# The first FFN of two blocks computed inside the attention of the last two blocks

### Which function is being tuned?

```python
x = x + ln(attention(ln(x)))                    # causal, 16 heads of 16, bf16
x = x + ln(fwht(silu(h @ W1.T) * (h @ W3.T)) @ W2.T)   # h = ln(x); 1024 hidden, f32
x = x + ln(h @ (Wr + Wc) + bias)                # 256 x 256 decay matrix
x = x + ln(sum_e w[e] * ((silu(h @ Wg[e]) * (h @ Wu[e])) @ Wd[e]))   # 8 experts of 256
```

### What does the change do?

- The first FFN of blocks 0 and 1 (16 of 32 units) becomes fillers in steps 8 to 15: `fg` (gate, 4 matmuls), `fu` (up, 4 matmuls), `fd` (down, 12 matmuls for half the hidden columns and half the outputs), all into `misc`.
- The gate's silu is `0.5 g (tanh(g/2) + 1)`: ScalarE takes the tanh, VectorE multiplies it with the gate straight from PSUM, ScalarE copies the up product with a factor 0.5, GpSimd multiplies both. ScalarE rounds the product to the high part, GpSimd subtracts for the low part. ScalarE copies the first half of a block's `fd`, VectorE adds the second.
- The preparation of W1, W3, W2 and of the decay matrix moves from steps 3 to 13 to steps 0 to 6. Layernorm and transpose of blocks 0, 1 and 2 for the FFN come in steps 6 to 14 (before, only block 0, in step 14).
- Stage 2 keeps 16 first-FFN units. When the last block's residual is done, block 0's chain starts with priority. Expert units of a block wait in the plan until that block's transposed input, and its router weights, have been issued. The load and split of six expert weights moves ahead, to every second unit from unit 5.

```diff
-NU0 = NB * C0
+NE = 2
+NU0 = (NB - NE) * C0
...
+def early_ffn():
...
+    def unit(b, c, s, i):
+        places.setdefault(s, []).extend([(i, ("fg", b, c)), (i + 1, ("fu", b, c)), (i + 7, ("fh", b, c))])
+
+    def down(b, half, s, i):
+        places.setdefault(s, []).extend([(i + 2 * c, ("fd", b, half, c)) for c in range(KC)])
+
+    for c, (s, i) in enumerate(((8, 15), (9, 5), (9, 14), (10, 4), (10, 13), (11, 5), (11, 13), (12, 17))):
+        unit(0, c, s, i)
+    down(0, 0, 10, 15)
+    down(0, 1, 12, 26)
+    for c, (s, i) in enumerate(((13, 4), (13, 11), (13, 18), (14, 3), (14, 9), (14, 18), (15, 4), (15, 11))):
+        unit(1, c, s, i)
+    down(1, 0, 14, 11)
+    down(1, 1, 15, 20)
...
-        if s == 3:
-            at(1, ("decay",))
-        if s in (5, 6, 7, 9):
-            at(2, ("prep13", (5, 6, 7, 9).index(s)))
-        if s in (10, 12):
-            at(2, ("hadamard", (s - 10) // 2))
...
+        if s == 0:
+            at(7, ("decay",))
+        if s in (1, 2, 3, 4):
+            at(1, ("prep13", s - 1))
+        if s in (5, 6):
+            at(3, ("hadamard", s - 5))
...
-    SPLITS = {C0 + 4 * e: ("split_gu", e) for e in range(E - 2)}
+    SPLITS = {5 + 2 * e: ("split_gu", e) for e in range(E - 2)}
...
+            if kind == "gate":
+                urgent = [slot + 1, after_ffn(0) + mixing(0) + before_experts(0)]
+                chains.insert(0, urgent)
+                chains.append([slot + 12, after_ffn(1)])
...
+        b, u = divmod(n - NU0, UB)
+        while 0 <= b < NB and (u == 0 and ("x3T", b) not in plan or u == 1 and ("rows", b, 0) not in plan):
+            run_slot()
...
+            if kind == "fu":
+                pool.wait_ge(S["misc_drained"], misc_no[it] + 1)
+                g.tensor_tensor(early_u[:], early_g, early_u[:], ALU.mult).then_inc(S["early_h"], 1)
+            elif kind == "fh":
+                pool.wait_ge(S["early_hi"], n + 1)
+                hi, lo = early_hid[c % len(early_hid)]
+                g.tensor_tensor(lo[:], early_u[:], hi[:].bitcast(F32), ALU.subtract).then_inc(S["early_lo"], 1)
...
+                elif kind == "fg":
+                    dve.wait_ge(S["early_tanh"], early_no[("fu",) + it[1:]] + 1)
+                    nc.vector.scalar_tensor_tensor(out=early_g, in0=early_t, scalar=1.0, in1=misc,
+                                                   op0=ALU.add, op1=ALU.mult).then_inc(S["misc_drained"], 1)
+                elif kind == "fd" and it[2] == 1:
...
+                    nc.vector.tensor_tensor(early_y[b][:, c, :], misc, early_y[b][:, c, :], ALU.add
+                                            ).then_inc(S["misc_drained"], 1)
...
+                elif kind == "fg":
...
+                    nc.scalar.activation(early_t, misc, ACT.Tanh, scale=0.5).then_inc(S["early_tanh"], 1)
+                elif kind == "fu":
...
+                    nc.scalar.activation(early_u[:], misc, ACT.Copy, scale=0.5).then_inc(S["misc_drained"], 1)
...
+                elif kind in ("fg", "fu"):
...
+                    for c in range(KC):
+                        whi, wlo = (w[:, c, P * u:P * (u + 1)] for w in w13[kind == "fu"])
+                        mm(misc, whi, XE[:, c, :], start=(c == 0), stop=False)
+                        m = mm(misc, wlo, XE[:, c, :], start=False, stop=(c == KC - 1))
+                    m.then_inc(S["misc_full"], 1)
+                elif kind == "fd":
...
+                    for j, (hi, lo) in enumerate(early_hid):
+                        whi, wlo = (w[:, first + j, P * c:P * (c + 1)] for w in w2)
+                        mm(misc, whi, hi[:], start=(j == 0), stop=False)
+                        mm(misc, whi, lo[:], start=False, stop=False)
+                        m = mm(misc, wlo, hi[:], start=False, stop=(j == len(early_hid) - 1))
```

More of the change, by code:

```diff
@@ L46 @@
 C0 = H0 // P
+EARLY_GAP = 328
 E = 8
@@ L95, in exp_tiles @@
             for h in range(R // hs) for kt in range(TB * qb + TB) for pr in range(h, h + hs // 2)]
+def early_ffn():
+    places = {}
+    def unit(b, c, s, i):
[10 more added lines that the diff above has]
+    down(1, 1, 15, 20)
+    return places
 def attention_plan():
@@ L125, in attention_plan @@
     later = []
+    early = early_ffn()
     issue_maxima(2)
@@ L148, in attention_plan @@
             at(8, ("ln_stats", ("post", qb - 1)))
-            at(10, ("ln_apply", ("post", qb - 1)), ("x1", qb - 1))
+            at(11, ("ln_apply", ("post", qb - 1)), ("x1", qb - 1))
         if qb + 1 < NB:
@@ L164, in attention_plan @@
             at(4, ln(3)[1])
-        if s == 3:
-            at(1, ("decay",))
-        if s in (5, 6, 7, 9):
-            at(2, ("prep13", (5, 6, 7, 9).index(s)))
-        if s in (10, 12):
-            at(2, ("hadamard", (s - 10) // 2))
-        if s in (11, 13):
-            at(5, ("w2T", (s - 11) // 2, 0))
-            at(9, ("w2T", (s - 11) // 2, 1))
+        if s == 0:
[4 more added lines that the diff above has]
+            at(3, ("hadamard", s - 5))
+            at(12, ("w2T", s - 5, 0))
+            at(15, ("w2T", s - 5, 1))
+        if s == 6:
+            at(1, ("ln_stats", ("ffn", 0)))
+            at(5, ("ln_apply", ("ffn", 0)))
+        if s == 7:
+            at(4, ("x1T", 0))
+        if s == 9:
+            at(8, ("ln_stats", ("ffn", 1)))
+            at(12, ("ln_apply", ("ffn", 1)))
+        if s == 12:
+            at(22, ("x1T", 1))
+        if s == 13:
+            at(20, ("ln_stats", ("ffn", 2)))
+            at(24, ("ln_apply", ("ffn", 2)))
         if s == 14:
-            at(6, ("ln_stats", ("ffn", 0)))
-            at(8, ("ln_apply", ("ffn", 0)))
-            at(11, ("x1T", 0))
+            at(27, ("x1T", 2))
+        for i, it in early.get(s, ()):
+            at(i, it)
         for i in range(n):
@@ L212, in ffn_plan @@
     STATS = 2
-    APPLY = 3
+    APPLY = 2
     SPLIT = 2
-    WEIGHTS = 3
+    WEIGHTS = 2
     VECTOR_COST = {"lsf": 18, "lsm": 18, "lsd": 30, "lse": 18, "lsz": 18, "lfm": 13, "lfe": 13, "add": 11,
@@ L219, in ffn_plan @@
     VECTOR_SLOT = 22
-    NEXT_ROUTE = 5
-    FIRST_ROUTE = 19
-    SPLITS = {C0 + 4 * e: ("split_gu", e) for e in range(E - 2)}
+    NEXT_ROUTE = (NU0 + 1, NU0 + UB, NU0 + 2 * UB - 1)
+    SPLITS = {5 + 2 * e: ("split_gu", e) for e in range(E - 2)}
     SPLITS.update({NU0: ("split_dn", 0), NU0 + 3: ("split_dn", 1), NU0 + 5: ("split_gu", E - 2),
@@ L229, in ffn_plan @@
     holder = None
+    urgent = None
     def after_ffn(b):
-        return [([("evac", b)], 1), ([("yT", b)], 1), ([("ls", ("f", b))], STATS),
-                ([("lf", ("f", b))], 1), ([("add", ("f", b))], 1)]
+        return ([([("evac", b)], 1)] if b >= NE else []) + [
+            ([("yT", b)], 1), ([("ls", ("f", b))], STATS), ([("lf", ("f", b))], 1), ([("add", ("f", b))], 1)]
     def mixing(b):
@@ L255, in run_slot @@
     def run_slot():
-        nonlocal slot, holder
+        nonlocal slot, holder, urgent
         load = 0
@@ L261, in run_slot @@
             if slot < ch[0] or kind in TAKE and holder not in (None, ch):
+                continue
+            if kind == "yT" and ch[1][0][0][0][1] > 1 and urgent in chains:
                 continue
@@ L277, in run_slot @@
         slot += 1
-    chains.append([1, [([it], 1) for it in LAST_BLOCK] + [([("gate",)], 1)] + rows(1)])
+    chains.append([1, [([it], 1) for it in LAST_BLOCK] + [([("gate",)], 1)] + rows(NB - 1)])
     for n in range(NU + 2):
[L281 to L285, removed]
+        b, u = divmod(n - NU0, UB)
+        while 0 <= b < NB and (u == 0 and ("x3T", b) not in plan or u == 1 and ("rows", b, 0) not in plan):
+            run_slot()
+        if n in NEXT_ROUTE:
+            b = NEXT_ROUTE.index(n) + 1
+            chains.insert(0, [slot, mixing(b) + before_experts(b)])
         if NU0 + UB < n < NU and (n - NU0) % UB == 1:
@@ L296, in ffn_plan @@
             if k < NU0 and k % C0 == C0 - 1:
[L297 to L301, removed]
+                b = NE + k // C0
+                parts = after_ffn(b)
+                chains.append([0, parts[0:1]])
+                chains.append([slot + (0 if b < NB - 1 else 12), parts[1:]])
             elif k >= NU0 and (k - NU0) % UB == UB - 1:
@@ L323, in sandwich_kernel @@
     exp_no = index_of(plan1, ("exp",))
-    misc_no = index_of(plan1 + LAST_BLOCK, ("xT", "qkv", "kT", "qT", "qmT", "oT", "aT", "y", "w2T", "x1T"))
+    misc_no = index_of(plan1 + LAST_BLOCK, ("xT", "qkv", "kT", "qT", "qmT", "oT", "aT", "y", "w2T", "x1T",
+                                             "fg", "fu", "fd"))
+    early_no = index_of(plan1, ("fu",))
     pv_no = index_of(plan1, ("pv",))
@@ L439, in sandwich_kernel @@
         rsum = sb(r2, "rsum", [P, TB, R], F32)
+        XE = sb(r2, "early_x", [P, KC, B], F32R)
+        early_u = sb(r2, "early_u", [P, B], F32)
+        early_hid = [[sb(r2, f"early_hid{j}_{i}", [P, B], F32R) for i in range(2)] for j in range(C0 // 2)]
+        sb(r2, "early_gap", [P, EARLY_GAP], F32)
```

(95 more changed lines are left out.)

### What does the profiler show before the change?

The page is one execution under the profiler, slowest core; times in us unless marked ns, Lnnn a source line. Parts: engine busy times, 40 slices in busy tenths (PEclk is TensorE's granted clock), DMA queues, the critical chain, the costliest instruction groups (busy, mean ns, idle before and its releaser), DMA issues.

```text
span 924.5 us, 13795 instructions
## 1 busy us (share of the span) xinstructions
PE 754.1 (82%) x5252; PEld 473.9 (51%) x5252; DVE 625.2 (68%) x1150; ACT 516.7 (56%) x727; POOL 399.2 (43%) x445
## 2 busy tenths in 40 slices
PE   1577777677877677877788998899989999999994
PEld 0333333232322222222236876688778778778883
DVE  7788797989979989898606556667764574452211
ACT  1356587657877667777893644445534433443322
POOL 4103577108810313000003665467567666756763
PEclk9889799989979989899999998999999999999998
DMA  3001100100010000100000010031111011011000
GB/s 102 23 2 24 46 1 10 61 1 1 24 24 25 1 1 1 46 1 1 1 1 1 24 46 23 0 138 46 46 47 46 23 46 46 23 47 46 23 0 23
DMA packets 20785, 25.30 MB, mean 27 GB/s; under 512 B 3280, under 2 KB 19152, under 8 KB 19696
## 3 DMA queue, kind: packets, MB, share of 16 engines
q1 hardware_dynamic: 20720, 24.43, 8.4%
HBM read 20.17 MB, written 2.16 MB: 24 GB/s over the span
## 4 chain that ended last, share of the span: by engine, by line
PE 45%; DVE 33%; ACT 12%; issue 6%; POOL 3%; DMA 0%; ACTq 0%; POOLq 0%; DVEq 0%
DVE pmax L751 20%; ACT pexp L830 7%; PE pair L1453 5%; PE pair L1455 5%; PE pair L1454 5%; PE pair L1416 3%; PE pair L1418 3%; PE pair L1417 3%; PE pair L956 3%; PE pair L938 3%; PE pair L1447 2%; PE pair L1448 2%; PE tail L976 2%; PE tail L1486 1%; DVE dtmp L701 1%
## 5 line engine op out<-in xcount | busy, mean ns | idle before, releaser
L751 DVE TENSOR_REDUCE pmax<-pair 128x2 f32<-128x1024 f32 (+3 forms) x320 | 325.8, 1060 | 49.8 <-PE pair L938 31.6
L830 ACT ACTIVATE pexp<-pair 128x1024 bf16<-128x1024 f32 (+3 forms) x320 | 278.4, 897 | 94.3 <-PE pair L962 56.7
L1290 DVE TENSOR_TENSOR act<-act,pair 128x512 f32<-128x512 f32 x96 | 65.8, 686 | 186.4 <-ACT act L1203 186.2
L1134 POOL TENSOR_TENSOR hid<-act,hid 128x512 fp32r<-128x512 f32 x96 | 125.4, 1307 | 133.1 <-ACT hid L1175 133.1
L956 PE MATMUL pair<-qmt,kz 64*128 64x512 bf16 (+3 forms) x640 | 122.8, 381 | 48.9 <-DVE pmax L751 43.0
L938 PE MATMUL pair<-kz,qt 64*128 64x512 bf16 (+3 forms) x640 | 122.8, 381 | 46.8 <-ACT pexp L830 24.7
L1175 ACT ACTIVATE hid<-act 128x512 fp32r<-128x512 f32 x96 | 60.5, 630 | 142.9 <-POOL act L1163 120.5
L1163 POOL TENSOR_TENSOR act<-act,wb 128x512 f32<-128x512 f32 x64 | 88.4, 1381 | 46.7 <-DVE act L1290 46.7
L649 POOL TENSOR_TENSOR sdb<-veb,half 128x4 bf16<-128x4 bf16 x12 | 12.3, 1024 | 222.4 <-DVE veb L693 222.4
L1203 ACT ACTIVATE act<-pair 128x512 f32<-128x512 f32 x96 | 57.0, 593 | 69.6 <-PE pair L1455 39.8
L956 PEld LDWEIGHTS pair<-qmt,kz 64*128 64x128 bf16 x640 | 31.5, 95 | 124.9 <-DVE pmax L751 81.5
(11 more groups left out here) (203 smaller groups left out, 1408.0 us busy)
## 6 DMA issues: line engine op xcount, KB each, us to landing
wb<-router_rows SPq DMA_DIRECT2D x8, 1024.0 KB, 4.7
stage<-in_wg SPq DMA_DIRECT2D x8, 256.0 KB, 2.7
stage<-in_wu SPq DMA_DIRECT2D x8, 256.0 KB, 2.9
stage<-in_wd SPq DMA_DIRECT2D x8, 256.0 KB, 5.0
out_x<-x SPq DMA_DIRECT2D x4, 512.0 KB, 2.9
kz<-kstack SPq DMA_DIRECT2D x12, 128.0 KB, 2.4
x<-in_x SPq DMA_DIRECT2D x4, 256.0 KB, 3.4
stage<-in_w1t SPq DMA_DIRECT2D x2, 512.0 KB, 3.9
```

Source lines behind the costliest of these rows:

```text
L751: nc.vector.tensor_reduce(pmax[s % 2][:, R * t + pr:R * t + pr + 3:2, c], pair[score_no[it] % 3][:, :, 0:w], AX.X, ALU.max).then_inc(S["ma ...
L830: nc.scalar.activation(pexp[n % PEXP][:, :, c0:B], pair[score_no[it] % 3][:, :, c0:B], ACT.Exp, scale=DH ** -0.5).then_inc(S["exp_done"], 1)
L1134: g.tensor_tensor(hid[n % 3][1][:], act_s[n % 3][:], hid[n % 3][0][:].bitcast(F32), ALU.subtract).then_inc(S["lo_done"], 1)
```

### How long did it take before?

| | |
|---|---|
| time, median of 3 runs | 928.24 us (927.57 to 930.02) |
| profiled execution | 926.36 us, span 924.5 us |
| TensorE busy | 754.1 us (82%) |
| VectorE busy | 625.2 us (68%) |
| ScalarE busy | 516.7 us (56%) |
| GpSimd busy | 399.2 us (43%) |
| 240 to 420 us (attention): TensorE, VectorE, ScalarE busy | 137.6, 162.5, 135.2 of 180 us |
| 480 to 600 us (first FFN): the same | 107.1, 72.0, 58.3 of 120 us |
| 660 to 840 us (experts): the same | 175.7, 99.7, 72.6 of 180 us |

### What was expected?

The last two attention blocks were taken as bound by the alternation of score tiles, with VectorE nearly full; block 0's chain limits the second stage's gain. 928 + 45 in the attention - 35 behind it = 938 us, range 908 to 956.

### Faster or slower?

The edit cost 12.2% of the run time.

The kernel takes 1042.5 us (1041.36 to 1043.58), 1.122 times the time before (95% interval 1.120 to 1.124): 113 us slower.

What follows compares the result with a forecast made beforehand.

Steps and rivals of the forecast that it cites:

- 45 more in the attention: Attention: VectorE's 14 us of passes, about 12 us of layernorms and about 20 us of new idle time, summed to +45 us.
- 35 less behind it: Second stage: router weights come earlier because block 0's chain starts sooner and has fewer rivals; about 35 us given back.
- Each filler keeps TensorE from the next score tile ... about 20 us of new VectorE idle: Attention: fillers delay score tiles by 0.9 or 2.7 us and share one PSUM bank, drained behind queued exponentials; about 20 us.
- 20 passes of 0.69 us: Attention: added VectorE passes for the fillers, priced by the alike pass from PSUM; 14 us.
- The weights come at about 90 instead of 124 us; the stage gives back 35: Second stage: block 0's chain starts about 20 us in and takes 70 us, before 83; gain about 35 us.
- The fillers cost 18 us and the stage behind gives back 40; then 906 us: Strongest way to the other side: fillers fall mostly into TensorE's holes, +18 us, and the second stage gives back 40.
- the 0.227 us of a matmul: Second stage: spacing of the 512-column matmuls; 224 moved ones take 51 us of TensorE out of the FFN stretch.
- the 26 us of work for VectorE: Attention: VectorE's added work, 14 us of filler passes and about 12 us for two more layernorms.

### Why was the prediction wrong?

Forecast were 938 us: 45 more in the attention, 35 less behind it. Measured are 1042.5 us. The direction was right, both terms were wrong.

**The main cause.** Work was moved out of a stage that is then held by a chain of dependent steps, into a stage where engines that work in order hand tiles to one another. The receiving stage got 115.7 us longer, the giving stage no shorter. In parts, from runs that leave something out: 30.4 us stay when all the moved FFN work is deleted (moved preparations and early layernorms); the 224 matmuls, put back without any reader, add 50.0 us; the passes by which other engines read them and hand them on add the last 35.3. (Put back first, with 40 of the matmuls, these hand-offs alone cost 53.6 us: the parts overlap.)

**"Each filler keeps TensorE from the next score tile ... about 20 us of new VectorE idle."** This is the step that failed most. Of the 45 us forecast for the attention, 26 were new work of VectorE and 20 its new idle time (the sum is 46). The work came out near that, 30.7 us. The idle time grew by 85.0 us: 16.7 stay with all the moved FFN work deleted, 47.7 come with the matmuls alone, 20.6 with their hand-offs. (15 of the 85 lie behind the last maximum, at 554.6 us, before 454.2, where only exponentials, their products and fillers are left; the forecast has no such stretch.) The sum let more than half of the matmuls' 51 us vanish in TensorE's holes (42 of 180 us in the window that it read). The holes are the time in which TensorE waits for a reader to free one of three score pairs, and they took in little: the matmuls alone made the attention 50.0 us longer, for a price of 50.8 us. In evenly spread pieces of two, instead of lumps of four and twelve, the same matmuls cost 28.2 us. So size and place of the lumps are close to half of that cost; that the readers run dry behind a long lump explains it, but wasn't shown by itself, and the rest stays open. What TensorE's lower granted clock adds (0.87 in the attention, before 0.92) wasn't isolated either.

The Trainium skill says of TensorE that "The MATMULs themselves stay in program order" ("TensorE: Matmul & The Clock Gate", Part 2, on what each phase is for). The runs agree: 50.8 us of matmuls placed ahead of score tiles ended the attention 50.0 us later.

**The hand-offs were counted as little more than work**: 20 passes of 0.69 us on VectorE, with their waits as a part of the 20 us of idle time. The 16 gate products did take 11.0 us, but VectorE stood 23.0 us ahead of them for ScalarE's tanh. The two largest waits were in no term. ScalarE stood 15.55 us for a GpSimd product that was queued behind 18 us of rotary work. TensorE stood 17.15 us for the Hadamard pass, which was moved into a step where GpSimd was at the rotary work of another block, ahead of the two blocks that the forecast looked at. With both, and six more units, placed otherwise the kernel took 1012.9 us, 29.6 less. Those orders could be read from the kernel's lists and the trace before, which shows GpSimd busy for 37 of the 60 us from 120 to 180 us; the prediction has no term for GpSimd.

**"The weights come at about 90 instead of 124 us; the stage gives back 35."** The start of block 0's chain was about right (25 us after the attention's end, put at 20). Its length failed: it was put at 70 us for fewer rivals and took 81.5, before 83.4. Rivals were still there: the chain of waits shows, within the 81.5 us, 15.3 us of matmuls of first-FFN and expert units and 8.8 us of GpSimd's other passes, most of them splits of expert weights that the change moved ahead. The router weights' transpose came 106.5 us after the attention's end, the first scaled product 29 us earlier than before. Then those 29 us went too, and the prediction had no term for that. Before, block 1's mix was done ahead of the first expert matmul (614 against 618.3 us). With the change it comes at 737.5, 52 us behind it, so the other blocks' chains stand among the experts. There TensorE worked 8.0 us more, and its idle time rose from 18.4 to 39.6 us; its waits for VectorE's pieces of these chains went from 3.8 to 19.1 us. That the chains cause this second part is read from the traces, not isolated by a run. That the chain sets the first is shown: with block 0's decay mix left out of it, the chain was 23.7 us shorter, and the stage fell by 27.3 us, of which at most 10.1 can be TensorE's own work. The change also gave this stage a new order, and no run takes that away; whether the old order would have given something back stays open.

**"The fillers cost 18 us and the stage behind gives back 40; then 906 us"** could not have happened with the rest of the change as it is: even with every filler deleted, and so with 51 us of TensorE's work gone, the kernel took 955.35 us.

What was right: the 0.227 us of a matmul, the 0.69 us of a pass from PSUM, the 26 us of work for VectorE nearly, and that block 0's chain would keep the second stage from shrinking by all of its 51 us.

### What carries over to other kernels?

Idle time of an engine in a stage of hand-overs is not room: before moving work into it, ask which buffer the idle engine waits for, and whether its readers can live off what is buffered for as long as the new piece lasts. Read every engine's list, not only its share: an item put behind 18 us of other work on GpSimd, the least busy engine, stopped ScalarE and TensorE for 15 us. And before moving work out of a stage, look at what holds that stage when the work is gone; where a chain of dependent steps holds it, less may come back than was moved out; here nothing did.

### What did the runs show of the hardware?

The tanh costs no table load among exponentials: 16 tanh passes of 0.597 us in the attention, and the trace has ten table loads before and after alike. The Trainium skill lists tanh in the same table set as the exponential ("ScalarE: Activation LUTs", the section on table sets); the trace agrees.

A filler can run at TensorE's lower clock, and then costs twice its price. In the last step, twelve matmuls of one filler stand in a row, the first nine mostly 0.43 us apart and the last four 0.22 to 0.24 (timeline of TensorE in the changed kernel). The granted clock was 0.51 from 577.6 to 580.9 us, the lower of the two levels of 1.2 and 2.4 GHz. In the 7.6 us before, at a granted clock of 1.00, TensorE was busy for 5.5 us with score tiles and other small matmuls and waited about 2 us for exponentials:

```profile
579.07 0.63 PE L1124 MATMUL tail<-early_hid,w 128*128 128x512 f32 x1
579.50 0.63 PE L1125 MATMUL tail<-early_hid,w 128*128 128x512 f32 x1
...
581.39 0.39 PE L1124 MATMUL tail<-early_hid,w 128*128 128x512 f32 x1
581.62 0.40 PE L1125 MATMUL tail<-early_hid,w 128*128 128x512 f32 x1
```

The lower level shows in the second stage as well: the granted clock is 0.69 in the mean, between the two levels, from 685.3 to 710.1 us, where the experts wait for their router weights and TensorE is busy for 15.3 of 24.8 us.
